# A decoder layer's cross-attention loop: deeper software pipeline and a plain float32 output product

**Profiler page.** The page is one execution under the profiler, slowest core; times in us unless marked ns, Lnnn a source line. Parts: engine busy times, 40 slices in busy tenths (PEclk is TensorE's granted clock), DMA queues, the critical chain, the costliest instruction groups (busy, mean ns, idle before and its releaser), DMA issues.

```text
span 301.7 us, 8115 instructions
## 1 busy us (share of the span) xinstructions
PE 284.0 (94%) x3353; PEld 243.9 (81%) x3353; DVE 146.7 (49%) x306; ACT 151.6 (50%) x313; POOL 94.2 (31%) x118
## 2 busy tenths in 40 slices
PE   8999999999999999999999999999976688999992
PEld 4778889889888889988888998989854467687782
DVE  4656674403144320244330114446779999457565
ACT  4673766530477551157754036764546557633351
POOL 7123455200166310026620013661234445120011
PEclk9999999999999999999999999999999999999999
DMA  7972000710000620000071000020000000000021
GB/s 240 291 272 60 3 3 3 268 42 3 2 2 0 205 90 17 2 2 2 30 252 21 12 0 2 2 72 2 1 2 0 2 3 2 2 0 2 0 70 52
DMA packets 9199, 15.39 MB, mean 51 GB/s; under 512 B 3472, under 2 KB 6032, under 8 KB 9168
## 3 DMA queue, kind: packets, MB, share of 16 engines
q1 hardware_dynamic: 9024, 14.79, 15.5%
q10 hardware_dynamic: 144, 0.13, 0.1%
HBM read 13.08 MB, written 0.92 MB: 46 GB/s over the span
## 4 chain that ended last, share of the span: by engine, by line
PE 79%; DVE 10%; ACT 4%; POOL 3%; issue 2%; DMA 1%; POOLq 0%; DVEq 0%; ACTq 0%
PE b_vo L967 27%; PE b_qk L967 26%; PE b_z L1049 5%; PE b_st L1032 5%; PE b_z L967 3%; PE b_st L967 3%; PE b_st L1013 2%; DVE mx L882 2%; DVE raw L889 2%; DVE rs L871 1%; PE b_st L1250 1%; PE b_vo L1305 1%; DMA raw<-weights 1%; POOL raw L408 1%; POOL w_l L349 1%
## 5 line engine op out<-in xcount | busy, mean ns | idle before, releaser
L349 POOL TENSOR_TENSOR w_l<-raw,w_h 128x256 fp32r<-128x256 f32 (+1 forms) x50 | 46.0, 929 | 76.6 <-ACT w_h L433 68.8
L967 PE MATMUL b_qk<-xt_h,w_h 128*128 128x448 f32 x128 | 48.0, 375 | 0.9 <-DVE xt_l L801 0.9
L967 PE MATMUL b_qk<-xt_l,w_h 128*128 128x448 f32 x128 | 46.8, 366 | 0.0
L967 PE MATMUL b_qk<-xt_h,w_l 128*128 128x448 f32 x128 | 46.8, 366 | 0.0
L699 DVE TENSOR_REDUCE mx<-b_st 120x8 f32<-120x448 f32 x16 | 10.0, 624 | 59.8 <-PE b_st L1032 59.8
L447 ACT COPY qT<-b_qk 128x448 f32<-128x448 f32 x32 | 17.2, 537 | 40.9 <-PE b_qk L967 39.7
L724 DVE TENSOR_TENSOR acc<-b_vo,acc 128x512 f32<-128x512 f32 (+1 forms) x16 | 10.0, 623 | 45.5 <-PE b_vo L967 45.5
L967 PE MATMUL b_vo<-w_h,z_h 128*128 128x256 f32 x112 | 31.6, 283 | 0.3 <-POOL w_l L349 0.3
L342 POOL TENSOR_TENSOR probn<-prob,rinv 120x448 f32<-120x448 f32 x16 | 15.1, 946 | 53.0 <-DVE rinv L711 53.0
L967 PE MATMUL b_vo<-w_l,z_h 128*128 128x256 f32 x112 | 31.4, 280 | 0.0
L967 PE MATMUL b_vo<-w_h,z_l 128*128 128x256 f32 x112 | 31.3, 280 | 0.0
(11 more groups left out here) (164 smaller groups left out, 628.2 us busy)
## 6 DMA issues: line engine op xcount, KB each, us to landing
raw<-weights SPq DMA_DIRECT2D x18, 512.0 KB, 4.1
acc<-x SPq DMA_DIRECT2D x1, 896.0 KB, 5.4
v<-v SPq DMA_DIRECT2D x56, 16.0 KB
raw<-weights SPq DMA_DIRECT2D x2, 384.0 KB, 6.6
out<-acc SPq DMA_DIRECT2D x3, 256.0 KB, 2.2
ctx_raw<-ctxT SPq DMA_DIRECT2D x2, 238.0 KB, 7.6
xraw<-xT SPq DMA_DIRECT2D x2, 224.0 KB, 3.2
xraw<-xT SPq DMA_DIRECT2D x1, 448.0 KB, 4.5
```

The source lines that it names most:

```text
L349: pool.tensor_tensor(cols(w_l), cols(raw), cols(w_h).bitcast(F32), ALU.subtract).then_inc(w_lo[m], 1)
L967: last = pe.matmul(out_, a, b, start=(start and n == 0), stop=(stop and n == len(steps) - 1), **kw)
```

**Starting point.**

- time before, median of 3 runs: 305.51 us (305.1 to 306.08)
- profiled execution, time: 303.49 us
- profiled execution, span: 301.7 us
- TensorE busy: 284.0 us (94%)
- VectorE busy: 146.7 us (49%)
- ScalarE busy: 151.6 us (50%)
- GpSimd busy: 94.2 us (31%)

**Task.**

```python
qp = q @ Wq.T
kv = latent_kv @ Wkv_expand.T
k, v = jnp.split(kv, 2, axis=-1)
# 16 heads of 16
scores = jnp.einsum('bhqd,bhkd->bhqk', qh, kh) * inv_sqrt_d
scores = jnp.where(causal, scores, jnp.finfo(scores.dtype).min)
attn = jax.nn.softmax(scores, axis=-1)
out = jnp.einsum('bhqk,bhkd->bhqd', attn, vh)
out = out.transpose(0, 2, 1, 3).reshape(b, sq, H)
return out @ Wout.T
# around it: x = layernorm(x + that), then the experts, which begin with
h = relu(jnp.einsum('bsd,de->bse', x, W1) + b1)
```

**Change tried.** The transposes of a pair move one round back (three behind the scores), the value product and the output product too (four, and five for the output product's index). A fourth probability buffer is laid over two buffers of the self-attention. The cross-attention output is kept in plain float32 in one copy, laid over the former `qT` and `kT`; its low part, and VectorE's instruction for it, are gone, and the output product is one plain float32 matmul for each half of the features instead of three float32r ones, with the output weights unsplit. Behind the loop the lists of TensorE, ScalarE and VectorE are reordered.

```diff
-        z2 = [halves(t, 0) for t in (z_h, z_l)]
+        z2 = qkT
-        p2 = [raw[:, i, :].rearrange("p (h m) -> p h m", m=SLOT) for i in (Q_, K_, O_)]
+        p2 = [raw[:, Q_, :].rearrange("p (h m) -> p h m", m=SLOT), p2_own,
+              raw[:, O_, :].rearrange("p (h m) -> p h m", m=SLOT),
+              probs[:].rearrange("p a b m -> p (a b) m")]
-        wout = [t[:, K_, :].rearrange("p (k n) -> p k n", k=KD)[:, :, 0:D] for t in (w_h, w_l)]
+        wout = raw[:, K_, :].rearrange("p (k n) -> p k n", k=KD)[:, :, 0:D]
...
# GpSimd
                 norm2(p)
-                if p == 5:
+                if p == 6:
                     inverse_deviation(4)
...
# ScalarE
             for u in range(PAIRS):
                 if u >= 3:
                     evac_pT2(u - 3)
-                    evac_z2_hi(u - 3)
-                if u == PAIRS - 1:
-                    normalize(4)
-                    evac_pT2(5)
+                if u >= 4:
+                    evac_z2(u - 4)
                 exp2(u)
...
             act.wait_ge(d_small, 48)
+            place_values(7)
+            evac_pT2(5)
+            normalize(4)
+            evac_z2(4)
             evac_xT(4, x2)
-            place_values(7)
-            evac_z2_hi(5)
+            evac_pT2(6)
+            evac_z2(5)
             relu(0)
-            evac_pT2(6)
             normalize(5)
+            evac_pT2(7)
             evac_logits(0)
-            evac_pT2(7)
...
# VectorE
                 sub2(u)
-                if u >= 3:
-                    evac_z2_lo(u - 3)
                 if u >= 1:
                     sums2(u - 1)
                     recip2(u - 1)
-                if (j := out2_after(u - 4)) is not None:
+                if (j := out2_after(u - 5)) is not None:
                     second_sums(j)
                     second_moments(j)
-            evac_xT(4, x2)
             sums2(7)
             recip2(7)
+            evac_xT(4, x2)
             second_sums(1)
-            evac_z2_lo(5)
             second_moments(1)
             softmax(0)
-            evac_z2_lo(6)
...
# TensorE, out2
-                    mm = three(b_qk[1][:, i * D:(i + 1) * D],
-                               [(tuple(z[:, k, cols] for z in z2), tuple(w[:, k, :] for w in wout))
-                                for k in range(KD)])
+                    for k in range(KD):
+                        mm = pe.matmul(b_qk[1][:, i * D:(i + 1) * D], z2[:, k, cols], wout[:, k, :],
+                                       start=(k == 0), stop=(k == KD - 1))
...
# TensorE, the loop and behind it
                 if u >= 3:
-                    pv2(u - 3)
-                if (j := out2_after(u - 4)) is not None:
-                    out2(u - 4, j)
-                if u >= 2:
-                    transposes2(u - 2)
+                    transposes2(u - 3)
+                if u >= 4:
+                    pv2(u - 4)
+                if (j := out2_after(u - 5)) is not None:
+                    out2(u - 5, j)
 
             pe.wait_ge(d_small, 48)
             latent_values(7)
             pe.wait_ge(values_placed, 7)
+            transposes2(5)
+            pv2(4)
             transpose_x(4)
             out2(4, 1)
+            transposes2(6)
             pv2(5)
             hidden(0)
-            transposes2(6)
+            transposes2(7)
             pe.wait_ge(sub2_done, PAIRS)
             pe.wait_ge(w_lo[V_], 2 * NG + 2)
             ranks(0)
             logits(0)
-            transposes2(7)
+            pv2(6)
             transpose_logits(0)
-            pv2(6)
+            out2(6, 2)
             ranks(1)
...
```

More of the change, by code:

```diff
@@ L61, in build @@
         xt_l = sb("xt_l", [P, KD, NB, SLOT], F32R)
-        qT = sb("qT", [P, N])
-        kT = sb("kT", [P, N])
+        qkT = sb("qkT", [P, 2, N])
+        qT, kT = qkT[:, 0, :], qkT[:, 1, :]
         v = sb("v", [P, PAIRS, G * E])
-        prob = sb("prob", [P, 8, SLOT])
-        probn = sb("probn", [P, 8, SLOT])
+        probs = sb("probs", [P, 2, 8, SLOT])
+        prob, probn = probs[:, 0], probs[:, 1]
         pT = sb("pT", [P, PAIRS, SLOT])
@@ L102, in build @@
         rs2 = sb("rs2", [P, 2, XH])
-        rinv2 = sb("rinv2", [P, 2, XH])
+        rinv2 = sb("rinv2", [P, 4, XH])
+        p2_own = sb("p2_own", [P, XH, SLOT])
         hT = sb("hT", [P, KD, 2 * P])
@@ L179, in build @@
         pn2_ready, t2_ready, t2_evac = sem("pn2_ready"), sem("t2_ready"), sem("t2_evac")
-        z2_ready, z2_hi, z2_lo = sem("z2_ready"), sem("z2_hi"), sem("z2_lo")
+        z2_ready, z2_evac = sem("z2_ready"), sem("z2_evac")
         out2_ready, out2_added = sem("out2_ready"), sem("out2_added")
@@ L398, in _ @@
                 pool.wait_ge(w_lo[m], (NG + 1) * G)
-            for t in p2[0:2]:
+            for t in (p2[0], p2[1], p2[3]):
                 pool.memset(t[:, :, S:SLOT], 0.0).then_inc(p2_zeroed, 1)
@@ L406, in norm2 @@
                 pool.wait_ge(recip2_done, p + 1)
-                rows = p2[p % 3][0:ROWS, :, 0:S]
-                pool.tensor_tensor(rows, rows, rinv2[0:ROWS, p % 2, :].unsqueeze(2).broadcast_to([ROWS, XH, S]),
+                rows = p2[p % 4][0:ROWS, :, 0:S]
+                pool.tensor_tensor(rows, rows, rinv2[0:ROWS, p % 4, :].unsqueeze(2).broadcast_to([ROWS, XH, S]),
                                    ALU.mult).then_inc(pn2_ready, 1)
@@ L602, in evac_pT2, with evac_z2 @@
                          ).then_inc(t2_evac, 1)
-            def evac_z2_hi(p):
+            def evac_z2(p):
                 act.wait_ge(z2_ready, p + 1)
-                act.copy(z2[0][:, :, p * 2 * S:(p + 1) * 2 * S], z2_bank).then_inc(z2_hi, 1)
+                act.copy(z2[:, :, p * 2 * S:(p + 1) * 2 * S], z2_bank).then_inc(z2_evac, 1)
             def exp2(p):
                 act.wait_ge(sub2_done, p + 1)
-                act.activation(p2[p % 3][0:ROWS, :, 0:S], p2[p % 3][0:ROWS, :, 0:S], ACT.Exp,
+                act.activation(p2[p % 4][0:ROWS, :, 0:S], p2[p % 4][0:ROWS, :, 0:S], ACT.Exp,
                                scale=XATTN_SCALE).then_inc(exp2_done, 1)
@@ L628, in _ @@
             act.wait_ge(d_small, 48)
+            place_values(7)
+            evac_pT2(5)
+            normalize(4)
+            evac_z2(4)
             evac_xT(4, x2)
-            place_values(7)
-            evac_z2_hi(5)
+            evac_pT2(6)
+            evac_z2(5)
             relu(0)
-            evac_pT2(6)
             normalize(5)
+            evac_pT2(7)
             evac_logits(0)
-            evac_pT2(7)
             logits_exp(0)
-            evac_z2_hi(6)
+            evac_z2(6)
             evac_xT(5, x2)
+            evac_z2(7)
             evac_avT(0)
-            evac_z2_hi(7)
             relu(1)
@@ L865, in evac_avT @@
                 dve.tensor_tensor(avT[1][n], avT_bank[n], avT[0][n].bitcast(F32), ALU.subtract).then_inc(avT_lo, 1)
-            dve.wait_ge(p2_zeroed, 2)
+            dve.wait_ge(p2_zeroed, 3)
             def sums2(p):
                 dve.wait_ge(exp2_done, p + 1)
-                dve.tensor_reduce(rs2[0:ROWS, p % 2, :], p2[p % 3][0:ROWS, :, 0:S], AX_X,
+                dve.tensor_reduce(rs2[0:ROWS, p % 2, :], p2[p % 4][0:ROWS, :, 0:S], AX_X,
                                   ALU.add).then_inc(sum2_done, 1)
@@ L875, in recip2 @@
                 dve.wait_ge(sum2_done, p + 1)
-                dve.reciprocal(rinv2[0:ROWS, p % 2, :], rs2[0:ROWS, p % 2, :]).then_inc(recip2_done, 1)
+                dve.reciprocal(rinv2[0:ROWS, p % 4, :], rs2[0:ROWS, p % 2, :]).then_inc(recip2_done, 1)
             scores_of = b_z[0:ROWS, :, :].rearrange("p a (h m) -> p (a h) m", m=SLOT)[:, :, 0:S]
@@ L884, in sub2 @@
             def sub2(p):
-                if p >= 3:
-                    dve.wait_ge(t2_ready, p - 2)
+                if p >= 4:
+                    dve.wait_ge(t2_ready, p - 3)
                 dve.wait_ge(max2_done, p + 1)
-                dve.tensor_tensor(p2[p % 3][0:ROWS, :, 0:S], scores_of,
+                dve.tensor_tensor(p2[p % 4][0:ROWS, :, 0:S], scores_of,
                                   mx2[0:ROWS, p % 2, :].unsqueeze(2).broadcast_to([ROWS, XH, S]),
                                   ALU.subtract).then_inc(sub2_done, 1)
[L893 to L897, removed]
             def second_sums(j):
@@ L934, in _ @@
             evac_avT(0)
-            evac_z2_lo(7)
             for j in (2, 3):
@@ L1245, in transposes2 @@
                 if p == 2:
-                    pe.wait_ge(p2_zeroed, 3)
+                    pe.wait_ge(p2_zeroed, 4)
                 if p > 0:
@@ L1250, in transposes2 @@
                     mm = pe.transpose(b_st[0:ROWS, h // 4, (h % 4) * P:(h % 4) * P + ROWS],
-                                      p2[p % 3][0:ROWS, 2 * h:2 * h + 2, :].rearrange("p a m -> p (a m)")[:, 0:ROWS],
+                                      p2[p % 4][0:ROWS, 2 * h:2 * h + 2, :].rearrange("p a m -> p (a m)")[:, 0:ROWS],
                                       ident[0:ROWS, 0:ROWS])
@@ L1259, in pv2 @@
                 if p > 0:
```

(11 more changed lines are left out.)

**Predicted.** VectorE was taken to pace the loop, TensorE to be nearly full from the first hidden product. Late addition +2.6, float32 +1.3, filled waits -0.6 gave +3.3 us; forecast 308.6 us, 80% between 305.2 and 310.3.

**After the run.** Slower: a run takes 1.4% more time than it did.

| | before | changed |
|---|---|---|
| median of 7 runs each, same chips | 305.1 us (304.04 to 306.08) | 309.68 us (307.81 to 310.77) |
| ratio, 95% interval | | 1.0137 [1.0102, 1.0172] |
| profiled execution, span | 301.7 us | 306.1 us |

A forecast was written before the change was run, and what follows sets the result against it.

The forecast's parts named there:

- the float32 product: Behind the loop: plain float32 output products cost TensorE about 0.26 us more for each of five tiles, about 1.3 us.
- the late addition: First output addition, round seven to eight: one 3.6 us round later less about 1.2 us saved, roughly 2.1 to 2.6 us.
- waits that are filled: Behind the loop: some of the slower float32 products' extra time falls into waits, taken off the sum as 0.6 us.
- its first term: The first output addition coming one round later, entered in the sum as +2.6 us from a range of 2.1 to 2.6.
- About 0.27 us saved in each of four middle rounds: In the loop: VectorE drops the output split's second half, rounds go from 3.88 to about 3.6 us, about 1.2 us saved.
- One more pair's transposes: Between first addition and first hidden product: TensorE runs about 1 us more transposes, taken from behind it, so they cancel.
- From the first hidden product on TensorE is nearly full: Behind the loop: from the first hidden product, at 253.64 us before the change, TensorE was taken as nearly full.
- The strongest way to the other side: Around the loop's end: second addition and later pairs fill TensorE's gaps, hidden product starts earlier, about 304 us; faster overall 0.2.

**Why the prediction was right.**

The prediction was 308.6 us, slower with a chance of 0.68; measured were 309.68 us, 1.0 to 1.7% slower. The main cause of the loss is the one it named: the first output product and its addition, which start the second layer norm of the first two tiles, go from the seventh round of the loop into the eighth, and TensorE needs those tiles to go on behind the loop. In the changed kernel their transposes come 2.14 us later, counted from the loop's first maximum, and TensorE idles 2.4 us for them (0.79 before); from that maximum to the end the trace is 3.94 us longer, so this is more than half of it. With this delay alone put into the kernel before, the time went from 305.15 to 310.34 us (in its trace the transposes came 4.01 us later, and a fall of TensorE's clock behind that cost 1.76 more); with the float32 product alone put into it, and the low part deleted, it stayed (304.81, ratio 0.9988 with an interval of 0.9969 to 1.0007).

The sum was 2.6 us for the late addition, 1.3 for the float32 product, less 0.6 for waits that are filled: 3.3 us. The trace has 2.14 and 1.29, a wait of 0.95 us that the sum lacks, and 0.44 less for the rest: 3.94. That the sum came so near is in part luck: its first term stood at the top of its own range, and that made up for half of the missed wait. (The forecast of 308.6 us is 3.1 above the 305.51 us of before, not 3.3.)

- *About 0.27 us saved in each of four middle rounds, 1.2 us by the seventh maximum, because the low part of the output split goes*: right in size (four times 0.27 is 1.08), wrong in the reason. A round takes 3.66 instead of 3.88 us; the seventh maximum comes 1.13 us earlier, counted from the first. But with the low part deleted alone it came only 0.30 us earlier: TensorE's transposes, which stand ahead of the next scores in its list, then still waited 1.5 us in all for GpSimd's normalization. The other 0.83 us came only with the transposes one round back, where that wait is gone. So most of the saving takes the deeper pipeline, which the prediction only held to cost nothing in the loop; what it gains by itself, with the low part left in, no run shows at full clock.
- *The addition comes 2.1 to 2.6 us later*: right. 2.23 us for the addition (a round of 3.66, less the 1.13, less 0.30 for the low part that stood ahead of it in its own round), 2.14 for the transposes.
- *One more pair's transposes ahead of the first hidden product are taken from behind it and cancel*: right in kind. That product comes 0.94 us later still, by these transposes (0.82 us) and the slower output product (0.32), less a wait of 0.22 that they fill, and behind it one pair's transposes less remain.
- *The float32 product adds 1.3 us behind the loop*: right as TensorE's work: the three products there took 1.73, 1.99 and 1.10 us, where they took 1.41, 1.41 and 0.71, together 1.29 more. With the float32 product alone they took 0.79 more, the loop gave back 0.60 us through the deleted low part, and the end came 0.13 us earlier: put in without the rest of the change it costs the kernel nothing. The 0.6 us taken off for filled waits cannot be read singly.
- *From the first hidden product on TensorE is nearly full*: wrong, and so a term of the sum was missed. It was read from the order before, where TensorE's list had the third output product behind the second hidden one. The change brings it forward, ScalarE still copies pair six's output, which it needs, only behind the exponential of the first logits, and TensorE waits 0.95 us for that copy. With these two instructions of ScalarE swapped, the way from the first hidden to the first expert product shrank from 16.56 to 15.67 us; it was 15.71 before. This wait is the second part of the loss; the four times of that run (307.05 to 310.3 us) are too spread to show it by themselves.
- *Not seen at all*: TensorE's clock. The changed kernel's eleven executions have mean granted clocks of 0.978 to 0.996; the four at or below 0.989 took 310.0 to 311.9 us, the other seven 307.8 to 310.8. Three of these seven took 309.47 to 310.77 us, so the clock is not the whole of the spread. In the traces with means of 0.994 and 0.995 the clock falls only behind the last product; in those with lower ones, all of them of other kernels, it falls to 0.50 for some microseconds in or behind the loop's gaps and the wait for the first tiles. With products of zeros in these gaps all four executions had 0.994 or more and lay within about 1.0 us of each other, where the changed kernel's eleven spread over 4.1; seven of those eleven had 0.994 or more as well, so that this is no proof. How much of the median the clock makes was not resolved. The Trainium skill ("TensorE: Matmul & The Clock Gate", "HAM oscillation — how this bites in real kernels") describes a kernel whose waits for DMA let TensorE's clock fall back to half, again and again. The traces here, where the waits are for other engines, agree as far as they go: the falls that were looked at ahead of the kernel's end lie in or behind such waits, at 0.50, but the same wait of 2.43 us that has a fall behind it in one execution (a granted clock of 0.57 over 4 us) has none in another (1.00).

The strongest way to the other side, that the later pairs would fill TensorE's gaps and the first hidden product come earlier, did not come: the work that could have filled part of the 2.4 us, the next pair's transposes (0.82 us), stands behind those of the normalized tiles in TensorE's list, and the trace has them in that order, although what they wait for was ready 1.9 us before TensorE went on. That moving them ahead would have gained time is read from the list and the trace and was not tried.

**What to carry to other kernels.**

When a pipeline inside a loop is made deeper, ask first what behind the loop waits for its first complete result: a round later there is a whole round (here 3.66 us, 2.1 us net of the shorter rounds) on the path, whatever the loop saves. If only the loop's stage is to be deepened, try to keep the piece that feeds the next stage where it was; that was not tried here. When one engine fills a round, look for a second wait that is nearly as long: deleting 0.29 us of VectorE's work a round gained 0.30 us in six rounds, until the deeper pipeline took GpSimd's normalization out of TensorE's way. When an instruction is brought forward in one engine's list, check where the other engines' lists have what it waits for; a trace of the old order does not show that wait.

**What was not expected of the hardware.**

- Plain float32 products of 128 x 256 show as two records each; eight records took 1.73 us, 0.43 us for one product, and twelve float32r ones 1.41 us, 0.12 for one. Three float32r products (0.35 us) are thus a little cheaper for TensorE than one in plain float32.
- The granted clock fell from 1.00 to 0.50 (2.4 to 1.2 GHz) in the middle of the kernel in the changed kernel with the split product put back, after stretches in which TensorE was busy for 1.19 and 1.02 of 2 us each; in the changed kernel, with the same busy times there, it did not fall. At 0.50 eight transposes took 1.8 us instead of 1.0. What decides between the two is not shown here.
